# Expert stage of a transformer tower on one core: four buffers in place of two for destinations, rest rows and results

### What is the reference?

```python
h = _layernorm(x + o, ln1_g, ln1_b)
t = h.reshape(b * s, d)
probs = jax.nn.softmax(t @ gate_W + gate_b, axis=-1)
idx = jnp.argmax(probs, axis=-1)
gw = jnp.max(probs, axis=-1)
hid = jax.nn.gelu(jnp.einsum('nd,edf->enf', t, W1) + b1[:, None, :])
out_all = jnp.einsum('enf,efd->end', hid, W2) + b2[:, None, :]
out = jnp.einsum('ne,end->nd', jax.nn.one_hot(idx, E), out_all) * gw[:, None]
```

### What was edited?

`rest`, `to` and `res` get four buffers each instead of two, with one semaphore per buffer for the loads of `rest` and for the scatters. `destinations` then waits for the scatter four tiles back instead of two, and the load of `rest` for the `res` four tiles back. So that the buffer number is a constant in the loop, GpSimd, SyncE and VectorE loop over four steps (8 steps written out, 4 iterations of 4) instead of two (6 written out, 9 iterations of 2). TensorE and ScalarE keep their loop of two steps.

```diff
-    def __init__(self, u, c, lag, tiles):
-        self.n = 2 * u + (c - lag)
+    def __init__(self, u, c, lag, tiles, steps=2):
+        self.n = steps * u + (c - lag)
         self.par = (c - lag) % 2
-        self.half = u + (c - lag) // 2
+        self.half = steps // 2 * u + (c - lag) // 2
+        if steps == 4:
+            self.ring = (c - lag) % 4
+            self.round = u + (c - lag) // 4
...
-    for i in range(2 * loop_from):
-        step(i // 2, i % 2)
+    for i in range(steps * loop_from):
+        step(i // steps, i % steps)
     with eng.Fori(loop_from, loop_to) as u:
-        step(u, 0)
-        step(u, 1)
-    for i in range(2 * loop_to, last):
-        step(i // 2, i % 2)
+        for c in range(steps):
+            step(u, c)
+    for i in range(steps * loop_to, last):
+        step(i // steps, i % steps)
...
-    rest = pair("rest", [P, ROW - P])
-    to = pair("to", [P, 1], I32)
-    res = pair("res", [P, P])
+    rest = four("rest", [P, ROW - P])
+    to = four("to", [P, 1], I32)
+    res = four("res", [P, P])
...
-    rest_in = [sem("rest_in_even"), sem("rest_in_odd")]
-    out_done = [sem("out_done_even"), sem("out_done_odd")]
+    rest_in = [sem(f"rest_in{i}") for i in range(4)]
+    out_done = [sem(f"out_done{i}") for i in range(4)]
     LOOP = (3, (SLOT_TILES - 1) // 2)
+    LOOP4 = (2, SLOT_TILES // 4)
...
-        pipeline(pool, [(send, 4)], SLOT_TILES, *LOOP)
+        pipeline(pool, [(send, 4)], SLOT_TILES, *LOOP4, 4)
         for i, q in enumerate(out_done):
-            pool.wait_ge(q, 16 * ((SLOT_TILES + 1 - i) // 2))
+            pool.wait_ge(q, 16 * ((SLOT_TILES + 3 - i) // 4))
...
         def load_rest(t):
-            reused(sp, "res_done", t)
-            sp.dma_start(rest[t.par][:, :], tile_at(place_last[t.par], P, ROW)).then_inc(rest_in[t.par], 16)
+            after(sp, s["res_done"], t.n - 3)
+            sp.dma_start(rest[t.ring][:, :], tile_at(place_last[t.par], P, ROW)).then_inc(rest_in[t.ring], 16)
...
         def destinations(t):
-            dve.wait_ge(rest_in[t.par], 16 * (t.half + 1))
-            after(dve, out_done[t.par], 16 * t.half)
-            nc.vector.tensor_copy(to[t.par][:, :], rest[t.par][:, AT_TOKEN - P:AT_TOKEN - P + 1])\
+            dve.wait_ge(rest_in[t.ring], 16 * (t.round + 1))
+            after(dve, out_done[t.ring], 16 * t.round)
+            nc.vector.tensor_copy(to[t.ring][:, :], rest[t.ring][:, AT_TOKEN - P:AT_TOKEN - P + 1])\
               .then_inc(s["to_made"], 1)
```

More of the change, by code:

```diff
@@ L98, in after, with pipeline @@
         eng.wait_ge(sem, count)
-def pipeline(eng, stages, tiles, loop_from, loop_to):
+def pipeline(eng, stages, tiles, loop_from, loop_to, steps=2):
     last = tiles + max(lag for _, lag in stages)
@@ L107, in step @@
         for stage, lag in stages:
-            t = Tile(u, c, lag, tiles)
+            t = Tile(u, c, lag, tiles, steps)
             if t.live:
                 stage(t)
-    for i in range(2 * loop_from):
-        step(i // 2, i % 2)
+    for i in range(steps * loop_from):
+        step(i // steps, i % steps)
     with eng.Fori(loop_from, loop_to) as u:
-        step(u, 0)
-        step(u, 1)
-    for i in range(2 * loop_to, last):
-        step(i // 2, i % 2)
+        for c in range(steps):
+            step(u, c)
+    for i in range(steps * loop_to, last):
+        step(i // steps, i % steps)
 def last_read(eng, users_of, user, t, tiles):
@@ L1434, in pair, with four @@
         return [sb(f"{name}{i}", shape, dt) for i in range(2)]
+    def four(name, shape, dt=F32):
+        return [sb(f"{name}{i}", shape, dt) for i in range(4)]
     NT, YB = banks[0:2], banks[2:4]
@@ L1469, in send @@
             pool.sem_inc(s["sending"], 1)
-            pool.indirect_dma_start(out=out, out_offset=bass.IndirectOffsetOnAxis(ap=to[t.par][:, 0:1], axis=0),
-                                    in_=res[t.par][:, :], in_offset=None).then_inc(out_done[t.par], 16)
-        pipeline(pool, [(send, 4)], SLOT_TILES, *LOOP)
+            pool.indirect_dma_start(out=out, out_offset=bass.IndirectOffsetOnAxis(ap=to[t.ring][:, 0:1], axis=0),
+                                    in_=res[t.ring][:, :], in_offset=None).then_inc(out_done[t.ring], 16)
+        pipeline(pool, [(send, 4)], SLOT_TILES, *LOOP4, 4)
         for i, q in enumerate(out_done):
-            pool.wait_ge(q, 16 * ((SLOT_TILES + 1 - i) // 2))
+            pool.wait_ge(q, 16 * ((SLOT_TILES + 3 - i) // 4))
     @block.sync
@@ L1499, in load_rest @@
         def load_rest(t):
-            reused(sp, "res_done", t)
-            sp.dma_start(rest[t.par][:, :], tile_at(place_last[t.par], P, ROW)).then_inc(rest_in[t.par], 16)
-        pipeline(sp, [(hand_over_place, 2), (read_place, 0), (load, 0), (load_rest, 3)], SLOT_TILES, *LOOP)
+            after(sp, s["res_done"], t.n - 3)
+            sp.dma_start(rest[t.ring][:, :], tile_at(place_last[t.par], P, ROW)).then_inc(rest_in[t.ring], 16)
+        pipeline(sp, [(hand_over_place, 2), (read_place, 0), (load, 0), (load_rest, 3)], SLOT_TILES, *LOOP4, 4)
     @block.tensor
@@ L1592, in residual @@
             done(dve, "ye_done", t)
-            nc.vector.scalar_tensor_tensor(out=res[t.par][:, :], in0=ye[t.par][:, :],
-                                           scalar=rest[t.par][:, AT_WEIGHT - P:AT_WEIGHT - P + 1],
-                                           in1=rest[t.par][:, 0:P], op0=ALU.mult, op1=ALU.add)\
+            nc.vector.scalar_tensor_tensor(out=res[t.ring][:, :], in0=ye[t.par][:, :],
+                                           scalar=rest[t.ring][:, AT_WEIGHT - P:AT_WEIGHT - P + 1],
+                                           in1=rest[t.ring][:, 0:P], op0=ALU.mult, op1=ALU.add)\
               .then_inc(s["res_done"], 1)
         pipeline(dve, [(fetch, 1), (bias2, 3), (hand_over_expert, 1), (read_expert, 0), (destinations, 3), (residual, 3)],
-                 SLOT_TILES, *LOOP)
+                 SLOT_TILES, *LOOP4, 4)
 def layout(x, w):
```

### What does the profiler show before the change?

One profiled execution on the slowest core, in us unless ns is written; L12 is line 12 of the kernel. 1 busy time (PEld: TensorE's weight loads), 2 busy tenths in 40 slices (PEclk: granted clock), 3 DMA queues, 4 the chain that ended last, 5 costly groups with the idle time before them and its releaser, 6 DMA issues. The chain is left out here.

```text
span 479.4 us, 12116 instructions
## 1 busy us (share of the span) xinstructions
PE 397.1 (83%) x3006; PEld 318.0 (66%) x3007; DVE 283.9 (59%) x1037; ACT 307.7 (64%) x1018; POOL 195.3 (41%) x378
## 2 busy tenths in 40 slices
PE   4869899999865178899999999999899882399992
PEld 4646666676634156678878778878677772399992
DVE  2345655766655335577887787887577545145551
ACT  1456567777752034688888889889588742167771
POOL 1414434333321222345445446445556546034443
PEclk9989899999975555899999999999899965599997
DMA  5566656655440497335435434500111112133331
GB/s 188 171 194 165 222 168 169 194 175 177 116 139 18 134 408 273 111 114 184 151 121 184 152 113 157 185 15 17 30 39 37 42 41 73 42 79 89 98 85 40
DMA packets 46732, 61.22 MB, mean 128 GB/s; under 512 B 23144, under 2 KB 39356, under 8 KB 45664
## 3 DMA queue, kind: packets, MB, share of 16 engines
q1 hardware_dynamic: 41392, 47.98, 32.0%
q10 hardware_dynamic: 2592, 7.08, 4.7%
q0 software_dynamic: 2704, 5.65, 4.0%
HBM read 43.70 MB, written 34.54 MB: 163 GB/s over the span
## 5 line engine op out<-in xcount | busy, mean ns | idle before, releaser
L518 ACT ACTIVATE ex<-s,less 128x64 f32<-128x64 f32 x144 | 36.3, 336 | 16.6 <-DVE less L682 15.5
L1082 ACT ACTIVATE ex<-bank,less 108x108 f32<-108x108 f32 x176 | 44.5, 361 | 0.9 <-DVE less L1381 0.9
L859 POOL TENSOR_TENSOR rstd<-ve,pow_col 108x1 f32<-108x1 f32 x66 | 39.5, 598 | 5.2
L1470 POOL DMA_INDIRECT out<-res,to x25 | 24.0, 962 | 42.6 <-DVE res L1593 41.7
L412 PE MATMUL bank<-w,patch 128*128 128x128 f32 x216 | 32.1, 305 | 9.1 <-DMA patch<-patches 6.8
L1007 PE MATMUL bank<-v,pT 108*108 108x68 f32 x352 | 38.8, 265 | 0.4 <-ACT pT L1107 0.4
L1553 ACT ACTIVATE hT<-bank,first_w 128x128 f32<-128x128 f32 x100 | 28.6, 369 | 14.6 <-PE bank L1520 14.6
L1007 PEld LDWEIGHTS bank<-v,pT 108*108 108x108 f32 x352 | 36.7, 181 | 1.2 <-ACT pT L1107 0.7
L412 PEld LDWEIGHTS bank<-w,patch 128*128 128x128 f32 x216 | 28.8, 213 | 9.9 <-DMA w<-weights 5.4
L676 DVE TENSOR_TENSOR s<-bank,bs 128x512 f32<-128x512 f32 x18 | 12.4, 691 | 38.7 <-DMA bs<-bd_dram 38.7
L856 POOL TENSOR_TENSOR ve<-mv,eps_ 108x1 f32<-108x1 f32 x66 | 13.1, 198 | 53.5 <-DVE mv L1262 53.4
(11 more groups left out here) (215 smaller groups left out, 1183.1 us busy)
## 6 DMA issues: line engine op xcount, KB each, us to landing
sorted_dram<-empty SPq DMA_DIRECT2D x16, 1217.4 KB, 6.0
bd_dram<-bd SPq DMA_DIRECT2D x18, 508.0 KB, 2.9
patch<-patches ACTq DMA_DIRECT2D x18, 384.0 KB, 3.3
bs<-bd_dram SPq DMA_DIRECT2D x36, 128.0 KB, 3.2
W_sb<-W SPq DMA_DIRECT2D x1, 2064.0 KB, 12.5
W_sb<-W SPq DMA_DIRECT2D x1, 2048.0 KB, 13.7
rest<-sorted_dram SPq DMA_DIRECT2D x25, 65.0 KB, 1.9
nt<-sorted_dram SPq DMA_DIRECT2D x25, 64.0 KB
```

The source lines that it names most:

```text
L518: e = nc.scalar.activation(ex[t.par][:, h * IMAGES:(h + 1) * IMAGES], s1[t.par][:, h, :], ACT.Exp, bias=less[t.par][:, h:h + 1])
L859: nc.gpsimd.tensor_tensor(rstd[t.par][:, :], ve[t.par][:, :], pow_col[0:G, :], ALU.pow)\
L1082: e = nc.scalar.activation(ex[t.par][:, h, :], S[0:G, h // HALF, (h % HALF) * G:(h % HALF + 1) * G], ACT.Exp, bias=less[t.par][:, h:h + 1])
L1470: pool.indirect_dma_start(out=out, out_offset=bass.IndirectOffsetOnAxis(ap=to[t.par][:, 0:1], axis=0), in_=res[t.par][:, :], in_offset=Non ...
```

### How fast was the old version?

| quantity | value |
|---|---|
| time, median of 3 runs | 481.41 us (476.63 to 482.63) |
| time of the profiled execution | 481.16 us |
| span of the profiled execution | 479.4 us |
| first transpose of the expert stage, from the span's start | 415.18 us |
| last product with W2 begins | 469.90 us |
| wait of `destinations` for earlier scatters | 5.5 us in 7 waits, longest 2.2 us |
| wait of the GpSimd scatter for `res` | 41.7 us in 23 waits |
| SyncE queue's wait for `res` | 9.3 us in 20 waits |
| `out<-res,to` issue on GpSimd | 25 of them, 962 ns each |

### What did the forecast say?

The prediction took TensorE to bound the middle of the expert stage. Gains of 1.8 us at the end and 0.7 us at the start, 2.5 us off 481.4 us, gave 478.9 us, range 475.0 to 482.0 us.

### Did it help?

Faster: a run takes 1.1% less time than it did.

The changed kernel took 479.65 us (median of 20 runs, 472.52 to 482.66), the kernel before 482.44 us (20 runs, 476.63 to 486.73). The ratio is 0.9893, with an interval of 0.986 to 0.9927. The ratio leaves out runs over 1.5% above the fastest of their kernel, which are 10 of the 20 of the changed kernel and 2 of the 20 of the kernel before, so it shows a larger gain (482.44 x 0.0107 = 5.2 us) than the medians (2.8 us). The kernel is a little faster, by clearly less than 2%.

What follows compares the result with a forecast made beforehand.

Steps and rivals of the forecast that it cites:

- two waits of `destinations` for earlier scatters: Expert stage, start and end: waits that four buffers remove, counted as 0.7 us and 1.8 us.
- the middle of the stage bound by TensorE: Mid expert stage: TensorE busy for all of a 5 us stretch, VectorE for half; a `to` buffer nearly always free.
- 1.8 us: End of stage: without the wait, the last scatter is issued at about 472.8 instead of 474.6.
- 0.82 us, GpSimd's idle time before a scatter: End of stage: the last scatter was taken to follow its `res` by 0.82 us.
- waits of `destinations` at the start: Loop start: a 0.96 us wait for a scatter delays the next `fetch` and the product with W1; counted 0.7 us.
- one hold-up of 0.29 us: Stage start: the product with W1, idle for 0.29 us, begins 0.10 us after the `fetch` ends.
- most of the other waits for slack: Waits of `destinations` total 5.5 us, 2.2 at the end; slack takes up most of the rest.
- the strongest way to lose: Four-step loop: 0.3 us later `fetch` on 16 looped tiles adds 4.8 us, giving 483.7 us; slower by over 2%: 0.03.
- most of the stage should not feel: Mid expert stage: two more buffers should change nothing, since a `to` buffer is nearly always free when needed.
- The forecast sum: Expert stage: 1.8 us at the end plus 0.7 us at the start, 2.5 us in all.
- idle time of an engine off the path: GpSimd's 41.7 us and SyncE's 9.3 us of waiting for `res` were claimed to be off the path.

### Why was the prediction right about the time and off in two sizes?

The forecast was a small gain, 478.9 us, from two waits of `destinations` for earlier scatters, with the middle of the stage bound by TensorE. The time came out at 479.65 us.

**Main cause.** With two buffers, VectorE may write a tile's destinations only when the scatter two tiles back has landed. At the end of the stage this wait, 2.2 us long, stood on the path to the last scatter. Four buffers remove it. The stretch from the last transpose to the end of the span shrank from 13.78 to 11.76 us, and with only these waits put back into the changed kernel, for the two last tiles, it took 13.65 us. The forecast counted 1.8 us here; 2.0 were measured between the two profiles, 1.9 by putting the waits back. A second execution of the kernel before, in which this wait was 1.7 us long, had an end of 13.19 us, so the gain there is 1.4 to 2.0 us and depends on when the scatter lands. One reading behind the 1.8 us was wrong without harm: the forecast took 0.82 us, GpSimd's idle time before a scatter, for the delay from `res` to its scatter. The two agree in that row only because the scatter before it ended just when the `res` did; after the change the delay was 0.8 us as well.

**The start: the right mechanism, sized too small.** The forecast said that waits of `destinations` at the start hold up the next copy of the expert's W1 and so TensorE, and counted 0.7 us. From the 4th to the 10th transpose the stage took 12.92 us before and 11.77 us after, so 1.15 us less; over all executions with the late rise of the clock, 12.77 and 12.92 us with two buffers stand against 11.73 to 12.08 us with four, 0.7 to 1.2 us less. With the waits of tiles 2, 3 and 4 alone put back into the changed kernel the stretch took 12.60 us, in an execution with an earlier clock, so the size is known only roughly. The forecast read one hold-up of 0.29 us and took most of the other waits for slack. In the timeline of before, the wait for tile 4 does the same once more:

```profile
431.22 0.15 DVE L1588 CAST to<-rest 128x1 int32<-128x1 f32 x1 [0.81 <-DMA out<-res,to]
431.96 0.43 DVE L1577 COPY first_w<-W_sb 128x516 f32 x1 [0.32 <-issue]
...
432.49 1.13 PE L1520 MATMUL bank<-t2T,first_w 128*128 128x128 f32 x8
```

The copy ends at 432.39, and the product follows 0.1 us later.

**The four-step loop: a risk that turned out a small gain.** The forecast named the longer loop as the strongest way to lose, up to 4.8 us if each copy of W1 came 0.3 us later. It went the other way. From the 10th to the 25th transpose the three executions with two-step loops on VectorE took 31.13, 31.13 and 31.15 us, the five with four-step loops 30.63 to 30.80 us, whether they had two buffers or four. The loop on VectorE shows up as idle time before the copy of W1, 2.5 us in 9 places before and 0.3 us in 2 after. So "most of the stage should not feel" the change held for the buffers and not for the loop, which came with them. How the earlier copies shorten TensorE's steps is read from the timelines only. Before, every second product with W1 began about 0.30 us after its transpose, and its copy ended some 0.1 us ahead of the transpose. After, every fourth began 0.18 us after its transpose, with the copy ended 0.27 us ahead; the kernel with four-step loops and two buffers had the same (0.17 to 0.19 us, with the copy ended 0.28 us ahead). The rows are from the kernel after:

```profile
443.41 0.43 DVE L1584 COPY first_w<-W_sb 128x516 f32 x1
444.11 0.27 PE L1520 MATMUL bank<-w,nt 128*128 128x128 f32 x1
```

**The sum.** The profiled stage became 64.22 - 60.52 = 3.7 us shorter: 2.0 at the end, 1.15 at the start, 0.4 in the middle and 0.1 ahead of the fourth transpose. The forecast sum was 2.5 us. The medians differ by 2.8 us, the ratio stands for 5.2 us; the start of the stage varies by 6.6 us from one execution to another, so the whole times cannot tell these figures apart. That the forecast time lies within 1 us of the median is partly luck: the start and the middle were each sized about 0.4 us too small, and the median of the kernel before, 481.4 us when the forecast was made, became 482.4 us with more runs.

**What carried it.** Put back to two buffers, the rest rows alone cost 0.3 us at the end, where the load of the last one comes late. The destinations and results, which the scatter reads, carry the rest of the buffers' gain. The 41.7 us that GpSimd waited for results before fell to 37.9 us, which is about the 3.7 us by which the stage shrank: idle time of an engine off the path, as forecast.

### What carries over to other kernels?

A ring that keeps pace in steady state can still be too short at the fill and at the drain of a pipeline, where the pace can be faster (two tiles took 3.8 us at the start of the stage, 4.2 us in the middle) and where the scatters waited for took longer: look at the waits of the first and the last tiles by themselves, since a total of 5.5 us hides 2.2 us that lie wholly on the path. A wait in one stage also delays the next stage on the same in-order engine, so ask which other engine needs that next instruction, and how far ahead of need it ends. Where buffers are rotated by unrolling a loop, measure the loop alone: here it was worth 0.3 us by itself (31.13 to 30.80 us in the middle of the stage).

### What did the runs show of the hardware?

The scatter took longer to free its buffer than its instruction suggests. GpSimd is busy for 0.96 us with one, but the `to` that waited for it followed 3.3 us after its issue at the start of the stage (423.61 to 426.93, kernel before; 2.9 to 4.25 us in the four other executions with that wait) and 3.6 to 4.4 us after it at the end, in the four executions in which the last tile but one waited for a scatter. In the middle of the stage, in the kernel before, the `to` two tiles later came 2.9 to 3.4 us after the issue with a wait of at most 0.4 us, and near the end one scatter had freed its buffer 2.4 us after its issue. Why the ones at the start and at the end took longer is not shown.

The Trainium skill, page "Perfetto Trace Analysis", section "DMA Instruction — SWDGE (GPSIMD)", says that the profiled end of such an instruction is when its last descriptor is written and not when the data have moved. The trace agrees: 0.96 us of instruction stand beside 3.3 us at the start and 4.4 us at the end, in the kernel before, until the buffer could be written again.

The Trainium skill, page "DMA: Bandwidth & Descriptors", section "Anatomy of one DMA — SWDGE (gpsimd) path", gives a fixed cost of about 2.0 us for a transfer, plus its bytes over 436 GB/s; for the 64 KB of one tile that is an estimate of 2.15 us. The scatter that held up the end is longer, 4.33 us from issue (466.11 to 470.44, in the changed kernel with the waits at the end put back), and the measurement decides.
